# An edge-attention layer on one core: the products of A2 for a batch of score units move behind the z of the next unit, with a semaphore of their own

**Trace summary.** One profiled execution on the slowest core, in us unless ns is written; L12 is line 12 of the kernel. 1 busy time (PEld: TensorE's weight loads), 2 busy tenths in 40 slices (PEclk: granted clock), 3 DMA queues, 4 the chain that ended last, 5 costly groups with the idle time before them and its releaser, 6 DMA issues. The chain is left out here.

```text
span 6570.7 us, 136809 instructions
## 1 busy us (share of the span) xinstructions
PE 4944.3 (75%) x35082; PEld 3936.6 (60%) x35449; DVE 4116.3 (63%) x9779; ACT 3023.7 (46%) x7687; POOL 3194.4 (49%) x3381
## 2 busy tenths in 40 slices
PE   7455557777778787778887778778788887779955
PEld 4343445666666666666666666666666666656754
DVE  7444445566656666666666666666666666656698
ACT  4232323444445445445544444454444554553455
POOL 3666665555555555555555555555555555520011
PEclk9677778889888888888888888888888888889999
DMA  8566666777777776666666666666666666647877
GB/s 232 142 200 204 205 194 204 215 213 211 220 215 224 216 206 192 184 190 185 192 181 193 181 191 181 189 184 188 184 185 184 194 192 183 194 132 204 228 178 180
DMA packets 1938650, 1276.39 MB, mean 194 GB/s; under 512 B 637803, under 2 KB 1830930, under 8 KB 1938445
## 3 DMA queue, kind: packets, MB, share of 16 engines
q1 hardware_dynamic: 1366693, 610.56, 37.8%
q0 software_dynamic: 154752, 435.99, 18.7%
q10 hardware_dynamic: 417000, 227.44, 12.6%
HBM read 703.28 MB, written 570.23 MB: 194 GB/s over the span
## 5 line engine op out<-in xcount | busy, mean ns | idle before, releaser
L1267 POOL DMA_INDIRECT slots<-rows,slot_i x3224 | 3108.2, 964 | 2570.3 <-ACT rows L1425 1271.2
L1322 PE MATMUL ps_row<-win,mixed 128*128 128x256 f32 x5904 | 1553.0, 407 | 108.8 <-issue 49.3
L1322 PEld LDWEIGHTS ps_row<-win,mixed 128*128 128x128 f32 x5904 | 1135.9, 204 | 290.8 <-issue 105.6
L1425 ACT ACTIVATE rows<-ps_row 128x512 f32<-128x512 f32 x1476 | 884.0, 599 | 887.9 <-remote 643.1
L857 ACT ACTIVATE low<-ps_z 128x512 f32<-128x512 f32 (+1 forms) x882 | 517.8, 587 | 1672.8 <-remote 945.8
L869 DVE TENSOR_SCALAR onehot<-ps_ls,part 128x512 bf16<-128x512 bf16 x686 | 330.5, 482 | 1376.5 <-remote 536.1
L1293 PE MATMUL ps_e<-ident,edges 128*128 128x128 f32 x3224 | 581.6, 309 | 378.0 <-ACT mixed L1414 268.9
L1488 ACT ACTIVATE early_v<-early_v,early_weight 128x128 f32<-128x128 f32 x2744 | 835.8, 394 | 13.6 <-issue 13.6
L1293 PEld LDWEIGHTS ps_e<-ident,edges 128*128 128x128 f32 x3224 | 471.6, 163 | 601.0 <-ACT mixed L1414 285.0
L1361 PE MATMUL ps_rank<-early_v,early_spot 128*128 128x128 f32 x5488 | 759.5, 294 | 36.9 <-issue 21.7
L776 PE MATMUL ps_z<-onehot,q_bits 128*128 128x512 bf16 (+1 forms) x2279 | 702.7, 410 | 86.4 <-issue 73.5
(11 more groups left out here) (220 smaller groups left out, 5279.3 us busy)
## 6 DMA issues: line engine op xcount, KB each, us to landing
u_rows<-slots SPq DMA_DIRECT2D x820, 258.0 KB, 3.2
early_v<-slots ACTq DMA_DIRECT2D x686, 258.0 KB
edges<-edge_attr_dram SPq DMA_DIRECT2D x403, 256.0 KB
q_bits<-qb_tab SPq DMA_DIRECT2D x882, 96.0 KB, 3.1
slots<-no_row SPq DMA_DIRECT2D x98, 528.0 KB
slots<-rows,slot_i POOLq DMA_INDIRECT x3224
slots<-no_row ACTq DMA_DIRECT2D x98, 396.0 KB
u_rows<-slots SPq DMA_DIRECT2D x134, 193.5 KB, 2.8
```

What stands on the lines that cost most here:

```text
L1267: pool.indirect_dma_start(slots_tab[h], bass.IndirectOffsetOnAxis(slot_i[:, u, j:j + 1], 0), rows[:, u, j, :], None).then_inc(scattered[u] ...
L1322: last = pe.matmul(bank[:, j % 2, :], mixed[:, u % 2, j, :], win[:, u, :], start=True, stop=True)
L1425: nc.scalar.activation(rows[:, u, 2 * k:2 * k + 2, 0:2 * U0].rearrange("p j (a c) -> p j a c", a=2)[:, :, :, 0:D], row_bank(s, k).rearrang ...
```

**Timings so far.**

| | before |
|---|---|
| time, median of 3 runs | 6604.59 us (6579.67 to 6610.05) |
| profiled execution, its own time / span | 6572.43 us / 6570.7 us |
| PE / PEld busy | 4944.3 us (75%) / 3936.6 us (60%) |
| DVE / ACT / POOL busy | 4116.3 (63%) / 3023.7 (46%) / 3194.4 us (49%) |
| mean granted TensorE clock | 0.863 |
| PE / DVE busy of 1000 us, 3200 to 4200 us | 801.64 / 643.18 us |

**Task.**

```python
h = jnp.maximum(_layernorm(x), 0.0)                    # node_features
h2, q, k, v = h @ Wn + bn, h @ Wq + bq, h @ Wk + bk, h @ Wv + bv
eh = edge_features @ We + be
attn_in = jnp.concatenate([q[src], k[tgt], eh], axis=-1)
hmid = jax.nn.leaky_relu(attn_in @ A1 + b1, 0.2)
scores = jax.nn.leaky_relu(hmid @ A2 + b2, 0.2)
w = jax.nn.softmax(scores.mean(axis=-1), axis=0)       # over all edges
out = jax.ops.segment_sum(w[:, None] * v[tgt], src, num_segments=num_nodes)
y = h2 + out
return x + gamma * (y - mean(y)) / jnp.sqrt(var(y) + 1e-5) + beta
```

**Change tried.** In the unit that follows a batch, the A2 products of the batch are issued behind that unit's z instead of ahead of its spread, and raise a semaphore of their own, `heads_made0`, once a batch. VectorE's `leaky_z` (which overwrites a `mid` buffer that the products read) and ScalarE's `raise_heads` wait for that semaphore. In that unit VectorE does `leaky_z` before `one_of` instead of after it. The sums that close the last body raise `unit_made` by two, so that its count stays.

```diff
@@ -717,8 +717,7 @@
         def heads_count(o, i, k):
 
             if o.inside:
-                i, k = unit_of(o, i, k)
-                return i * o.units + k // BATCH * BATCH + (batch_size(o, i, k) + 2)
+                return batch_at(o, i, k) + 1
             i, k = unit_of(o, i, k)
             return i * o.units + k // BATCH * BATCH + (batch_size(o, i, k) + 4)
 
@@ -932,7 +931,7 @@
-                       low_ready=sem("low_ready0"), mid_ready=sem("mid_ready0"), s_ready=unit_made,
+                       low_ready=sem("low_ready0"), mid_ready=sem("mid_ready0"), s_ready=sem("heads_made0"),
@@ -1332,13 +1331,13 @@
                     def unit(i, k):
-                        if ended(o, i, k - 1):
-                            batch_heads(pe, o, *ended(o, i, k - 1))
                         if has_unit(o, i, k + 1):
                             spread_lo(pe, o, *unit_of(o, i, k + 1))
                         if ended(o, i, k - 2):
                             sum_heads(pe, o, *ended(o, i, k - 2))
                         make_z(pe, o, i, k).then_inc(unit_made, 1)
+                        if ended(o, i, k - 1):
+                            batch_heads(pe, o, *ended(o, i, k - 1)).then_inc(o.s_ready, 1)
@@ -1391,8 +1390,8 @@
                             pe.wait_ge(o.scored, LAST_BODY)
-                            batch_heads(pe, o, LAST_BODY, LAST_UNIT).then_inc(unit_made, 1)
-                            sum_heads(pe, o, LAST_BODY, LAST_UNIT).then_inc(unit_made, 1)
+                            batch_heads(pe, o, LAST_BODY, LAST_UNIT).then_inc(o.s_ready, 1)
+                            sum_heads(pe, o, LAST_BODY, LAST_UNIT).then_inc(unit_made, 2)
@@ -1717,11 +1716,14 @@
                     def unit(i, k):
+                        if ended(o, i, k - 1):
+                            leaky_z(dve, o, i, k)
                         if has_unit(o, i, k + 1):
                             one_of(dve, o, *unit_of(o, i, k + 1))
-                        leaky_z(dve, o, i, k)
                         if ended(o, i, k - 1):
                             keep_heads(dve, o, *ended(o, i, k - 1))
+                        else:
+                            leaky_z(dve, o, i, k)
```

**After the run.** The edit hardly moved the run time (+0.32%).

| | before | after |
|---|---|---|
| time, median of 33 runs each | 6591.05 us (6557.05 to 6629.23) | 6613.8 us (6574.14 to 6656.93) |
| ratio | | 1.0032, 95% interval 1.0018 to 1.0046 |
| span of the profiled execution | 6570.7 us | 6634.5 us |
| PE / PEld busy | 4944.3 / 3936.6 us | 5038.5 / 3947.9 us |
| mean granted TensorE clock | 0.863 | 0.874 |

The change made the kernel slower by a third of a per cent, some 22 us. The two profiled executions stand 64 us apart, three times as far as the medians, so what follows from this pair is read for its places and directions, and sizes near half a per cent are taken from the timed runs.

The account below looks back on a forecast made before the run. TensorE was taken to set the pace, busy some 800 us of every 1000. About 60 us for the hidden spread and nothing for ScalarE's earlier scaling took 6604.6 us to 6545 us, range 6475 to 6615 us.

Parts of the forecast that it names:

- The stand at a boundary: Before the A2 products TensorE waits for VectorE's leaky ReLU, 2.31 us in one boundary; the wait stays, the 0.61 us spread enters it.
- With 0.4 to 0.6 us at each of about 171 boundaries this is 70 to 100 us ... so I count about 60 us: At batch boundaries, the spread hidden in TensorE's wait saves 70 to 100 us, counted as about 60 because some stands are short.
- The gaps inside the 32 passes should only move with the code: In the A2 products, about 5 us with gaps in the boundary shown: the gaps just move with the code; no size given.
- The strongest way to the other side: VectorE's leaky ReLU and one-hot follow the A2 products, TensorE waits; 0.5 us a boundary beyond what is hidden, near 6690 us; slower 0.15.

**Why the prediction was wrong.**

**The outcome and its main cause.** A 1% gain was forecast (6545 us), and the kernel became 0.32% slower (33 runs each, 6591.05 to 6613.8 us). The loss goes with the order of TensorE's instructions: with the A2 products put back ahead of the spread, and all else of the change kept, the kernel took 0.9998 of before (0.9973 to 1.0023), and with only VectorE's new order undone 1.0033 (1.0017 to 1.005). The two intervals just touch, and with two bodies to a turn of the loop the orders took 6590.02 and 6593.6 us, too close to tell apart. Time was saved at the batch boundaries and more of it lost between them: in the traces, per body of four steps (two batches), -3.2 us at the two boundaries and +4.0 us in the other half steps, +1.89 us of it in the half step just ahead of the second boundary. Three more pairs of traces of the two orders show the same exchange, 2.6 to 3.6 us saved at the boundaries and 3.0 to 3.6 us lost elsewhere; the net, about 0.3 us a body, is an estimate from the timed runs.

**The stand at a boundary was read rightly.** The forecast was that TensorE stands there until VectorE has the leaky ReLU, and that the spread of the next unit fits into this stand, 0.4 to 0.6 us a batch. The spread did move into it (it started at 3111.81, the leaky ReLU ended at 3112.58), and TensorE's idle time from 1300 to 5850 us fell by 48 us. The boundaries became 1.04 and 2.19 us shorter, more than a hidden spread can give: that part was not foreseen.

**The step that failed: "With 0.4 to 0.6 us at each of about 171 boundaries this is 70 to 100 us ... so I count about 60 us".** It takes a saving at one place of TensorE's stream for a saving of the loop, because TensorE is busy 800 us of 1000. The runs say otherwise: the term of 60 us saved measured as some 22 us lost. With 12 of the 16 A2 products of each batch left out of the kernel before, the two boundaries of a body became 8.5 us shorter and the body 1.2 us; 7.3 us came back in other half steps. TensorE has hold-ups of some 5 us in which its matmuls start singly, 0.7 us apart, and its signals reach the others some 3 us and at times 7 us late. Before the change one of them fell inside the A2 products or in the half step ahead of them, in turns (correlation -0.89 between the lengths of the two half steps, sum of their means 17.8 us); after it long hold-ups sat mostly in the half step ahead (median 10.3 us instead of 5.5), and the sum is 17.5 us. So most of what the second boundary won was a hold-up that moved, not work that was hidden. That it is one and the same hold-up is argued from these lengths and not shown by a run.

**"The gaps inside the 32 passes should only move with the code"** was right as a sentence and wrong as a weight: it stood at the end and priced nothing, though those gaps were as large as the wait (in the boundary shown, 5 us for 32 passes that take 1.1 us elsewhere, behind a stand of 2.3 us; 3.2 us for the 32 passes in the mean) and moved with the new order.

**The strongest way to the other side** was that VectorE's leaky ReLU and one-hot come late behind the products and their gaps, and TensorE waits for them, for 6690 us. The sign was right, the size was not (6613.8 us), and neither of the mechanisms tried carries it: with the one-hot put ahead of the leaky ReLU again the loss stayed (1.0033), and with products of 0.5 us instead of 2.8 us the new order was still 0.7% slower than the old one (five and four runs). A wait of this kind is there but small: from 2200 to 5200 us TensorE waited 40.3 us for ScalarE's copy of the rows, 17.7 us before.

**The range.** 6613.8 us lies within the stated 6475 to 6615 us by 1 us. That is luck and not support: the range was laid around a gain and is wide enough to take in a small loss.

**What stays open** is why TensorE falters and what fixes the length of a body near 57 us. It isn't the jump back of the loop (half as many jumps: 0.9998 of before) nor instructions loaded anew (in 42 of 77 bodies no packet started in the instruction queues, and they are as long as the others, 57.4 against 57.5 us), nor the loads of u_rows and early_v (DMA share 0.67 to 0.46: 0.9983), and it isn't the density of the A2 products themselves (three quarters of them gone: 0.62 us a batch). Nor does the lower clock begin it: in the hold-up that was looked at, the first four single matmuls start at a granted clock of 1.00. GpSimd's scatter was not tried, and whether TensorE is really idle in a hold-up, or behind records whose ends are modelled, isn't known. Why the new order is the slower one of two orders with nearly equal sums at that hold-up isn't shown either, only in which half steps.

**What to carry to other kernels.**

When an engine that seems to set the pace has gaps for which no wait accounts, a saving at one place is not a saving of the loop: cut a whole turn of the loop into parts, and look where the time of one part goes when another is shortened. Leaving out most of the suspected work is a cheap test of that; here 8.5 us went from two parts and 1.2 us from the whole. A single pair of traces shows where time moves, not a net of a few tenths of a per cent: here the nets of four pairs ran from +0.8 to -0.3 us a body. Idle time of TensorE that falls while its matmuls per 1000 us fall too is no gain.

**What the hardware showed unexpectedly.**

- TensorE's semaphores came late and those of the other engines did not, by the semaphore records of the traces. In before, the signal of a finished z came within 50 ns of the last matmul's recorded end in 83% of the cases when the DMA engines were under 30% busy in the microsecond behind that end, and in 10% when they were over 90% busy; the late ones came some 3 us late in the median, at times 7 us. The signals of VectorE and ScalarE came about 10 ns behind their ends. The recorded end of a matmul is modelled, so it is open how much of this is a late signal and how much a late end. With 31% less of DMA share the pattern and the time stayed, so the loads that were cut don't cause it.
- In a hold-up TensorE starts single matmuls 0.7 us apart (3451.28, 3452.03, 3452.76, 3453.51) though the spread's one-hot was there at 3451.01. The steps are nearly even: from 1300 to 5850 us the time between two starts lies between 0.65 and 0.80 us some 250 times in before and some 440 times in after, with a median of 0.73, and such times gather again about 1.44 us.
- The time at half clock, from the granted clock, fell by the change from some 1135 to 1020 us of 4550 us without a gain: matmuls recorded as busy at half clock took some 855 us before and 835 us after, the rest of the fall was idle time.
